# A third streamed table for quad 2 of an embedding tower, with the strip sums two tables ahead

## The diff under test

Quad 2 looks up three streamed tables and gathers seven, where it looked up two and gathered eight; the number of streamed tables stays four. The strips are cut anew: ScalarE's has 20 rows where it had 25, and VectorE's have 26 where they had 25, 24 and 24. VectorE's strips and splits no longer stand in the step with their table's number: step 0 sums all three strips of table 0 and two of table 1, steps 1 and 2 three strips each, step 3 one. The splits of tables 0 and 1 stand in step 1, that of table 2 in step 2 between the pair products and the lookup that needs it, that of table 3 at the end of step 3. ScalarE sums 24 rows in each of steps 0 to 2 and 8 in step 3.

```diff
--- before.py
+++ after.py
@@ -75,10 +75,10 @@
 STREAM_LOW = P
 STREAM_ROWS = -(-12500 // STREAM_LOW)
 
-STREAMED = (0, 0, 2, 4)
+STREAMED = (0, 0, 3, 4)
 X = max(STREAMED)
 
-STRIPS = ((0, 25), (25, 50), (50, 74), (74, STREAM_ROWS))
+STRIPS = ((0, 26), (26, 46), (46, 72), (72, STREAM_ROWS))
 SCALAR_STRIP = 1
 
 
@@ -144,9 +144,15 @@
 
 STEP_UNITS = {2: [(NQ + i, 2) for i in range(STREAMED[2])], 4: [(NQ + i, 3) for i in range(STREAMED[3])]}
 
-VECTOR_STRIPS = {g: [(g, k) for k in range(len(STRIPS)) if k != SCALAR_STRIP] for g in range(X)}
-SCALAR_STRIPS = {g: [g] for g in range(X)}
-TABLES_IN_STEP = {g: [g] for g in range(X)}
+
+VECTOR_STRIPS = {0: ([(0, 0), (0, 2)], [(0, 3)], [(1, 0), (1, 2)]),
+                 1: ([(1, 3)], [], [(2, 0), (2, 2)]),
+                 2: ([(2, 3)], [], [(3, 0), (3, 2)]),
+                 3: ([(3, 3)], [], [])}
+SCALAR_STRIPS = {0: [(0, 0, 20), (1, 0, 4)], 1: [(1, 4, 20), (2, 0, 8)], 2: [(2, 8, 20), (3, 0, 12)],
+                 3: [(3, 12, 20)]}
+
+SPLITS = {1: ([0], [], [1]), 2: ([], [2], []), 3: ([], [], [3])}
 
 
 def build(nc, ids, ids_T, dense, tables, small_rows, stream_rows, coef, const, w1, w2, b2, w3, rows_of_2, out):
@@ -377,8 +383,8 @@
 
 
         strips = [(i, k) for i in range(X) for k in range(len(STRIPS))]
-        vector_strips = [strip for g in VECTOR_STRIPS for strip in VECTOR_STRIPS[g]]
-        scalar_tables = [i for g in SCALAR_STRIPS for i in SCALAR_STRIPS[g]]
+        vector_strips = [strip for g in VECTOR_STRIPS for part in VECTOR_STRIPS[g] for strip in part]
+        scalar_tables = list(range(X))
         SCALAR_ROWS = STRIPS[SCALAR_STRIP][1] - STRIPS[SCALAR_STRIP][0]
 
         def strip_slot(strip):
@@ -691,11 +697,16 @@
                     for j in range(first, min(last, found)):
                         keep(unit_of_step[g] + j, sel_ps)
 
-                mine = VECTOR_STRIPS[g] if g in VECTOR_STRIPS else []
-
-                def strips_of(first, last):
-                    for strip in mine[first:last]:
+                begin, middle, end = VECTOR_STRIPS[g] if g in VECTOR_STRIPS else ([], [], [])
+                split_middle, split_pairs, split_end = SPLITS[g] if g in SPLITS else ([], [], [])
+
+                def sum_strips(which):
+                    for strip in which:
                         sum_strip(strip)
+
+                def split_tables(which):
+                    for i in which:
+                        split_stream(i)
 
                 late = g + 2 == STEPS
                 if late:
@@ -717,26 +728,27 @@
                             last_y(t - 1)
                     last_y(TT - 1)
                     return
-                strips_of(0, 1)
+                sum_strips(begin)
                 if (g + 1, 0) not in ROW_TURNS.values():
                     row_sums(g + 1, 0)
                 kept_of(0, 1)
                 h1_low(g, 0)
+                sum_strips(middle)
                 if (g + 1, 1) not in ROW_TURNS.values():
                     row_sums(g + 1, 1)
+                split_tables(split_middle)
                 kept_of(1, 2)
                 double(g + 1)
                 pairs(g + 1, nxt, 0)
+                split_tables(split_pairs)
                 kept_of(2, 3)
                 pairs(g + 1, nxt, 1)
                 h1_low(g, 1)
                 kept_of(3, 4)
                 for c in range(3):
                     zt_low(g + 1, nxt, c)
-                strips_of(1, len(mine))
-                if g in TABLES_IN_STEP:
-                    for i in TABLES_IN_STEP[g]:
-                        split_stream(i)
+                sum_strips(end)
+                split_tables(split_end)
 
             def w1_low(c):
                 dve.wait_ge(w1_hi_made, c + 1)
@@ -859,8 +871,8 @@
             def step(g):
                 nxt = 1 - g % 2
                 found = len(STEP_UNITS[g]) if g in STEP_UNITS else 0
-                strip_rows = [(i, row) for i in (SCALAR_STRIPS[g] if g in SCALAR_STRIPS else [])
-                              for row in range(SCALAR_ROWS)]
+                strip_rows = [(i, row) for i, first, last in (SCALAR_STRIPS[g] if g in SCALAR_STRIPS else [])
+                              for row in range(first, last)]
 
                 def hots(first, last):
                     for j in range(first, min(last, found)):
```

## What the kernel has to compute

```python
e = jnp.stack([tbl_0[ids[:, 0]], ..., tbl_38[ids[:, 38]]], axis=1)   # 2048 x 39 x 64
s = jnp.sum(e, axis=-1)
z = s[:, _ROW] * s[:, _COL]                                          # 741 pairs, _ROW < _COL
h = jnp.concatenate([z, dense_ctx], axis=1)                          # 2048 x 757
h = jnp.maximum(h @ W_top1 + b_top1, 0.0)                            # 757 x 512
h = jnp.maximum(h @ W_top2 + b_top2, 0.0)                            # 512 x 256
y = h @ W_top3                                                       # 256 x 1
```

## Baseline

| | before |
|---|---|
| time, median of 3 runs | 206.38 us (206.19 to 206.89) |
| the profiled execution: time, span | 205.23 us, 203.4 us |
| TensorE busy | 181.4 us (89%) |
| VectorE busy | 123.5 us (61%) |
| ScalarE busy | 97.0 us (48%) |
| GpSimd busy | 134.9 us (66%) |
| granted TensorE clock, mean | 0.992 |
| chain that ended last | GpSimd's gathers 53%, TensorE 22%, issue 17% |

### One profiled run, no edit

How to read it: one execution, slowest core, us unless ns; L and a number is a source line. 1 busy time by engine, 2 the same in 40 slices (tenths; PEclk the granted TensorE clock), 3 DMA queues, 4 the chain that set the end, 5 groups by cost and what they waited for, 6 DMA issues and landing times.

```text
span 203.4 us, 3433 instructions
## 1 busy us (share of the span) xinstructions
PE 181.4 (89%) x1238; PEld 141.7 (70%) x1238; DVE 123.5 (61%) x203; ACT 97.0 (48%) x348; POOL 134.9 (66%) x144
## 2 busy tenths in 40 slices
PE   0859899999999757999799999989969999999993
PEld 0733254444425337999799879989857999999882
DVE  2275557774648977568968965878567146046225
ACT  3554255444469361757748745946414314123330
POOL 3777777777777877877877777777778777720000
PEclk9999999999999997999999999999999999999999
DMA  5968999999991147912963961711111111100000
GB/s 157 307 217 276 342 338 391 387 335 349 263 367 49 26 119 246 331 35 60 407 246 85 411 218 29 234 25 26 29 26 19 29 26 26 29 13 0 0 3 2
DMA packets 12358, 32.94 MB, mean 162 GB/s; under 512 B 3374, under 2 KB 4758, under 8 KB 11190
## 3 DMA queue, kind: packets, MB, share of 16 engines
q1 hardware_dynamic: 7846, 28.20, 40.1%
q0 software_dynamic: 4352, 4.47, 9.7%
q10 hardware_dynamic: 144, 0.07, 0.1%
HBM read 32.64 MB, written 0.08 MB: 161 GB/s over the span
## 4 chain that ended last, share of the span: by engine, by line
POOL 53%; PE 22%; issue 17%; DMA 3%; DVE 3%; ACT 0%; DVEq 0%
POOL rows L482 53%; PE h_ps L1054 12%; PE h_ps L1087 4%; DMA ids_sb<-in_ids 2%; PE zt_ps L1030 1%; DMA rows<-in_tbl,ids_sb 1%; PE h_ps L1190 1%; PE zt_ps L1087 1%; DVE z L639 1%; DVE kept L602 1%; PE sel_ps L1087 1%; PE sel_ps L1054 1%; PE looked_ps L995 0%; PE looked_ps L1104 0%; PE zt_ps L1044 0%
## 5 line engine op out<-in xcount | busy, mean ns | idle before, releaser
L482 POOL DMA_INDIRECT rows<-in_tbl,ids_sb x136 | 134.1, 986 | 43.7 <-issue 41.1
L1054 PE MATMUL h_ps<-zt_hi,w_hi 128*128 128x256 f32 x168 | 48.0, 286 | 3.0 <-DVE w_lo L743 3.0
L1054 PE MATMUL h_ps<-zt_lo,w_hi 128*128 128x256 f32 x168 | 47.5, 283 | 0.0
L1054 PE MATMUL h_ps<-zt_hi,w_lo 128*128 128x256 f32 x168 | 47.4, 282 | 0.0
L1054 PEld LDWEIGHTS h_ps<-zt_hi,w_hi 128*128 128x128 f32 x168 | 32.3, 192 | 4.5 <-DVE w_lo L743 4.1
L1054 PEld LDWEIGHTS h_ps<-zt_lo,w_hi 128*128 128x128 f32 x168 | 32.4, 193 | 0.3
L1054 PEld LDWEIGHTS h_ps<-zt_hi,w_lo 128*128 128x128 f32 x168 | 32.2, 192 | 0.0
L602 DVE SCALAR_TENSOR_TENSOR kept<-low_spread,const_sb,h_ps 96x512 f32<-96x512 uint8 (+1 forms) x24 | 17.7, 743 | 10.8 <-PE h_ps L964 10.8
L834 ACT ACTIVATE piece<-piece 128x64 f32<-128x64 f32 x100 | 24.0, 245 | 0.0
L662 DVE SCALAR_TENSOR_TENSOR h_lo<-h_ps,h_hi 128x512 fp32r<-128x512 f32 x14 | 9.6, 688 | 21.5 <-ACT h_hi L856 21.5
L790 ACT ACTIVATE onehot<-a_ps 128x512 fp32r<-128x512 f32 x24 | 14.3, 594 | 14.6 <-PE a_ps L955 14.1
(11 more groups left out here) (125 smaller groups left out, 295.9 us busy)
## 6 DMA issues: line engine op xcount, KB each, us to landing
piece<-in_small SPq DMA_DIRECT2D x9, 1024.0 KB, 14.2
piece<-in_stream SPq DMA_DIRECT2D x8, 800.0 KB, 8.0
piece<-in_stream SPq DMA_DIRECT2D x8, 768.0 KB, 7.1
rows<-in_tbl,ids_sb POOLq DMA_INDIRECT x136, 2.4
piece<-in_w SPq DMA_DIRECT2D x2, 768.0 KB, 18.5
low_spread<-low_dram SPq DMA_DIRECT2D x6, 192.0 KB, 6.2
low_spread<-low_dram SPq DMA_DIRECT2D x3, 256.0 KB, 17.9
piece<-in_w SPq DMA_DIRECT2D x1, 512.0 KB
```

The lines of the kernel that those rows point to most:

```text
L482: nc.gpsimd.indirect_dma_start(out=rows[:, slot, t, f * D:(f + 1) * D], out_offset=None, in_=tables[f], in_offset=bass.IndirectOffsetOnAxi ...
L1054: last = nc.tensor.matmul(out_ap, lhs[a][:, k, m * P:(m + 1) * P], rhs[b][:, k * NB:(k + 1) * NB], start=(k == 0 and (a, b) == terms[0]), ...
```

## Measured

The edit cost 2.7% of the run time.

| | before | changed |
|---|---|---|
| time, median (lowest to highest), 5 runs each | 206.38 us (204.82 to 207.00) | 211.60 us (210.51 to 220.22) |
| ratio to before | | 1.0267, 95% interval 1.0223 to 1.0311 |

The change makes the kernel slower by 2.7%. The execution profiled with these runs was the one of 220.22 us; ahead of step 0 TensorE was busy only 1.05 us from 20 to 25 us and had a clock of 0.50 from 25 to 35 us. Ratios compare undisturbed executions only, so they can differ from the ratio of two medians.

The account below looks back on a forecast made before the run. TensorE, almost without pause from about 150 us, and GpSimd's gathers were taken as bounds. About 4.5 us of pauses go, 1.5 us of lookup and about 1 us of new pauses come: 2 us less, 204.4 us, range 202.4 to 206.8.

Parts of the forecast that it names:

- step 1 keeps its pause: Step 1: TensorE's pause there was to stay as it was; no size given.
- The other side of the bet: Steps 0 to 2: VectorE's order holds TensorE longer than steps 3 and 4 return; about 207.5 us, slower 0.16.
- New pause in step 0: Step 0: a strip between first low half and pairs holds up the transposes by about 1 us.
- The extra lookup: Step 2: one more lookup unit costs about 1.5 us of TensorE and 743 ns of VectorE.
- The third table's split ahead of its lookup: Step 2: the split before the lookup makes the transposes about 2.5 us later than before.
- step 3 gave back: Step 3: one strip for three and no wait for ScalarE return step 2's delay of about 2.5 us.
- Pauses that go: TensorE's pauses for pair products, kept lookups and gathers, before about 150 us: about 4.5 us go.
- The wait for ScalarE's rows: VectorE's 2.88 us wait for ScalarE's strip rows goes, since ScalarE sums 20 fewer rows.
- The gathers: Quad 2 loses four; step 5's gathers land some 5 us earlier and VectorE's 3.03 us wait goes.

## Review

### Why the prediction was wrong

**The main cause of the outcome.** The change brings VectorE's sum of one strip from the end of step 1 to its start, while the load of that strip still can't begin before ScalarE has finished, at the end of step 0, the strip whose buffer it reuses. VectorE stood 3.88 us for the load (5.85 us in another trace), TensorE paused 4.21 us (6.18 us) for the pair products that stand behind the sum, and its clock was down behind the pause. With two of ScalarE's rows moved ahead of the end of step 0, and nothing else (the mended kernel, below), the pause was 0.41 us and the kernel took 0.9927 times the time of before (0.9877 to 0.9977), where the change as it is took 1.0406 times (1.0334 to 1.0479) on the same chip; with all ten of its runs counted, the mended kernel's median was 205.63 us and that of before 205.80 us. In the other direction, that one early sum put alone into the kernel before made it 1.0230 times as long (1.0140 to 1.0319). Taking it away undoes the loss, and putting it in brings a loss of that kind.

**What it cost, in the two traces.** From the changed kernel's span of 211.4 us to the mended kernel's 203.7 us there are 7.7 us. The interval between the transposes of batches 1 and 2 is shorter by 3.80 us (18.08 and 14.28), that between batches 2 and 3 by 1.54 us (19.16 and 17.62): the first is the pause, the second mostly the slow clock behind it (from 110 to 115 us it was 0.73 in the mean, in the mended kernel 1.00). The other 2.36 us lie ahead of step 0, where the two kernels are the same; they are from run to run and not from the two rows.

**The step that failed.** The prediction said that "step 1 keeps its pause", 1.27 us before. It laid out VectorE's new order by the durations of its sums and took every strip as there when it was wanted. The time at which a strip can be there was not worked out: which buffer it goes into, who reads that buffer last, and when. VectorE wanted this strip at 98.9 us, its load began at 98.05 us and took 4.70 us, and the pause grew to 4.21 us. In the kernel before the strip's load began just as late (26.7 us after the first transposes of batch 0, in the changed kernel 26.6 us), but its sum stood at the end of step 1, some 12 us behind the load's start, so the same dependency cost nothing. None of the waits of TensorE or VectorE showed it then; the waits of the queue that issues the loads did: from 70 to 140 us it stood 41.8 us for ScalarE's strip rows, in three pieces, the longest 15.6 us.

**The other side of the bet was named with the wrong mechanism.** The prediction gave 207.5 us if VectorE's fuller steps 0 to 2 held TensorE longer than the later steps return. In the mended kernel the fuller steps cost about what was said (1.10 us in step 0, 1.72 us in step 2); the loss came from idle time, not from work, and the clock, which the prediction left out, was a part of it.

**New pause in step 0, forecast as about 1 us: right.** The strip between the first low half and the pairs made the interval to the transposes of batch 1 longer by 1.10 us (18.47 to 19.57), with a pause of 1.11 us that was not there before; the clock dipped in both there (0.77 and 0.70 from 80 to 85 us). Two other traces, each with the same work in step 0 as one of these and without a dip, give 16.93 us for the old order and 18.46 us for the new, 1.53 us apart.

**The extra lookup, forecast as about 1.5 us: right.** With two lookups in place of three in the mended kernel, the interval between the transposes of batches 2 and 3 was 1.69 us shorter (15.93 and 17.62). The third table's split ahead of its lookup added nothing that shows: with two lookups and the split in its new place the interval was what it was before (15.90). Counted from batch 0, the transposes of batch 3 stood 2.25 us later than before, forecast as 2.5 us, and step 3 gave back 1.18 us of it.

**Pauses that go, forecast as 4.5 us: a little less, and the term was not well founded.** The rows that it went by held 4.0 us of TensorE's pauses after 90 us, of which 1.27 us were to stay, so they did not carry 4.5 us. The wait for ScalarE's rows did not go either: VectorE stood 2.83 us for them, now at the end of step 3, where TensorE did not wait. In the mended kernel the interval to batch 2 is 0.57 us shorter than before (14.85 and 14.28), that to batch 4 1.18 us (16.77 and 15.59) and that to batch 5 2.20 us (19.19 and 16.99), together 3.95 us. Against them stand 1.10 us in step 0 and 1.72 us between batches 2 and 3 (15.90 and 17.62). That leaves 1.1 us in these traces, 0.7% or 1.5 us by the ratio, and 0.2 us by the median of all ten runs, where the prediction had 2 us. So even for a kernel whose strips are there in time, which this one was not, the sum was on the high side.

**The gathers, forecast to bound the kernel and to come 5 us earlier: right that they bound, what it brings is open.** In the kernel before they set the end of step 4, and VectorE's 3.03 us of waiting for them went. In the mended kernel with two lookups and so all eight gathers in quad 2, VectorE waited just 0.62 us for them, and the interval between batches 4 and 5 was the same 16.99 us as with seven. But that trace had come to step 0 2.28 us later than the trace of before, and the start of step 0 differs as much and more between kernels that are the same ahead of it (5.45 us in one pair of traces); an estimate from the two, for a start as early as before, is a wait of 2.9 us. So it does not show that the four gathers taken away bring nothing. Times of 0.9927 and 0.9971 (0.9933 to 1.0010) with three and two lookups have overlapping intervals, and which of the two is better stays open.

**Why the loss was not absorbed.** In the kernel before, the chain lies on the gathers up to step 5, and 2.2 us of step 4 (19.19 against 16.99 us) are time in which TensorE waits for them, so a delay ahead of it is free up to about that size. With the early sum alone put into the kernel before, the interval was 17.08 us: 2.1 us of the delay came back there. In the changed kernel the chain holds no gather at all: TensorE carries 74% of it, and of the 11.0 us by which the transposes of batch 3 started later (128.23 and 117.23 us) 3.4 us came back up to those of batch 5 and nothing behind them.

**A late buffer costs by itself, too.** When the sum was put back to the end of step 1 in the changed kernel and the load left late, the ratio was 1.0110 (1.0048 to 1.0172), where the mended kernel had 0.9927. VectorE no longer waited for a strip, but the loads are issued in order, so the next table's strips stood behind the late one; ScalarE waited 4.88 us for its own and made the high part of h1 late, and TensorE waited 3.4 us for the low part.

### What to carry to other kernels

When a consumer is moved earlier, trace its input back through the ring: number the loads, find the buffer's last reader, which may be another engine's, and the time at which that reader is done; add the DMA's time to landing, and only then lay out the consumer's order. The waits of the queue that issues the loads are the place to look: here they held the dependency before any engine did. Loads that one queue issues in order pass their wait on to every load behind, so a late buffer can hurt engines that have nothing to do with it (ScalarE, 4.88 us). The Trainium skill says in "Perfetto Trace Analysis", "Optimization Strategy", to find the gaps of the engine in question, what it waits for and what updates that semaphore; here that led from TensorE's pause over VectorE and a DMA to two rows of ScalarE.

### What the runs showed of the hardware

A pause of TensorE of 4.2 to 6.2 us was each time (three traces) followed by a stretch at the lower clock: eight transposes took 1.79 to 1.97 us in place of 1.09 us. The clock's mean was 0.73 over the 5 us behind the shorter pause and 0.50 behind the longer one. The length of one pause doesn't decide it: a pause of 3.42 us (the late sum in the changed kernel) left the clock at 1.00, while in the kernel before it had a mean of 0.77 from 80 to 85 us, behind 5 us in which TensorE was busy 2.78 us and its longest pause was 2.22 us. Nor do these figures decide it: in two other kernels the same piece of the program (2.78 and 2.79 us busy, longest pauses 2.22 and 2.21 us) was followed by a clock of 1.00. What does is not settled here. With the same program in it, the interval from batch 0 to 1 was 18.47 us with the dip (the kernel before) and 16.93 us without (the early sum put into it).

The stage ahead of step 0, which is the same in all these kernels but for the size of the strips loaded in it, ended at different times: the first transposes of batch 0 started between 68.01 us (clock at 1.00 up to 75 us) and 75.60 us (clock at 0.50 from 25 to 35 us, behind a stretch with TensorE busy 1.05 us out of 5). The mended kernel's ten runs spread from 203.44 to 209.44 us, and nineteen of the kernel before, beside them, from 204.57 to 207.36 us. It would fit that a kernel whose chain lies on its gathers hides some of the late start and one whose chain lies on TensorE does not, but that was not tested.
